# A reordered prologue: earlier input loads, low weights by TensorE, response stores from ScalarE's queue

## The chip, the cores and the metric

The kernel runs on one core of a Trainium2 chip. The metric is the device time of one execution in microseconds (us). TensorE is called PE, VectorE DVE, ScalarE ACT, GpSimd POOL and SyncE SP in the rows, as the profile does.

## The reference, cut to what matters

```python
# x: (B=32, H=64, L=1024)
K = 2 * real(sum_n Ct[h,n] * exp(dtA[h,n] * arange(L)))        # one response of 1024 values per head
y = irfft(rfft(x, 2L) * rfft(K, 2L))[..., :L] + x * D[:, None]   # causal convolution along L
x = x + y * (arange(L) < length[:, None, None])                  # length: one per batch entry
base  = x @ weight.T + bias                                      # weight: (1024, 1024)
delta = (x @ lora_A[labeler]) @ lora_B.T                         # rank 32, lora_A one of 5 per batch entry
x = x + base + 0.5 * delta
```

## The kernel before, in words

The 64 heads are worked on in 16 groups of four heads; a group is 128 tokens (4 heads by 32 batch entries) of 1024 time steps. For a group g the work is, in order:

- *Response.* `phases`, `waves`, `decays` and `powers_of_w` (VectorE, ScalarE, with `phase_parts` on GpSimd) make the factors wave and coef. `sum_states` multiplies them on TensorE, `responses` copies the result to k_raw, `store_k` writes it as rows to DRAM, and `load_t` reads each row back as a 128 x 1024 block in which every partition is shifted by one element (t_raw).
- *Convolution.* `high_blocks` (ScalarE) rounds a t_raw block to t_sb, `low_blocks` (VectorE) keeps what the rounding left. `transpose_x` and `evacuate_x` bring the group's x into place, `low_u` (GpSimd) makes its low part. `convolve(g, h)` is the chain of matmuls of one head (L947 to L952). `copy_low_y`, `masked` and `residual` make x1, `high_x1` and `low_x1` split it.
- *Projection.* `second(g, j, part)` multiplies x1 by the weights, in three parts of columns (L966 to L968; part 0 also has lora_A's 160 columns). `choose_ax`, `transpose_ax` and `evacuate_ax` pick a token's own lora_A result, `update(g, part)` (L989) adds lora_B and the bias, and `finish` copies the part out.

Every matmul operand is split into a high and a low half, so a product takes three matmuls. So the weights, too, are wanted as wt_h and wt_l. Once, in the prologue, each of the eight 128-row blocks W0 to W7 of weight is loaded (`load_w`, into memory that other buffers use later), transposed into PSUM by `transpose_w`, copied to wt_h by `high_w` on ScalarE and subtracted to wt_l by `low_w` on VectorE (L867). A block's place in PSUM is `p_w[ob]`; three places are used in turn, all of them parts of p_out and p_conv, which `second` and `convolve` write later. `has_low(ob)` makes TensorE wait until a place is free.

The order is written out by hand: each engine has its own list of steps and waits on semaphores of the others. In the prologue the lists mix the weights' and lora's preparation with groups 0 to 3; then `pipeline` runs step(1) to step(15). In step(g) TensorE does `second(g)`, group g+1's convolution and `sum_states(g+3)`; SyncE's queue issues nearly all transfers, each behind the waits ahead of it.

## Time and profile before

| | |
|---|---|
| median of 3 runs | 442.64 us (441.65 to 443.96) |
| the profiled execution, its own time | 442.01 us |
| its span, first to last instruction | 439.9 us |
| TensorE busy, mean granted clock | 396.6 us (90% of the span), 0.972 |
| VectorE, ScalarE, GpSimd busy | 295.8, 208.3, 73.0 us |

The span is the time between the first and the last instruction of one profiled execution; its own time is 2.1 us longer. Busy times of engines overlap. A granted clock of 1.00 is TensorE at 2.4 GHz, 0.50 is 1.2 GHz.

### The profile page before, as it was taken

To read this page: it belongs to the slowest core of one execution; us is meant where nothing else is said; L and a number is where in the kernel's file an instruction comes from. 1 tells how busy PE (TensorE), PEld (TensorE's weight loads), DVE (VectorE), ACT (ScalarE), POOL (GpSimd) and SP (SyncE) were. 2 spreads that over 40 slices of the span, in tenths; PEclk is the share of its full clock that TensorE was granted. 3 is DMA by queue.
4 is the path that set the end of the run, shared out by engine and by line. 5 is a ranking of instruction groups with operands and counts; after the bars stand their busy time and mean duration, and the time that the engine had idled before them with its cause. 6 is when DMAs were issued, how large, how long until landed. Compare 5 with 4: busy or idle time off the path is not lost.

```text
span 439.9 us, 7607 instructions
## 1 busy us (share of the span) xinstructions
PE 396.6 (90%) x2717; PEld 390.0 (89%) x2717; DVE 295.8 (67%) x578; ACT 208.3 (47%) x348; POOL 73.0 (17%) x69
## 2 busy tenths in 40 slices
...
DMA packets 24089, 55.97 MB, mean 127 GB/s; under 512 B 10496, under 2 KB 10760, under 8 KB 24072
## 3 DMA queue, kind: packets, MB, share of 16 engines
...
q10 hardware_dynamic: 276, 0.29, 0.2%
q8 instruction: 11, 0.18, 0.2%
q14 instruction: 6, 0.05, 0.0%
...
## 4 chain that ended last, share of the span: by engine, by line
PE 80%; DVE 4%; ACT 2%; issue 1%; ACTq 0%; DVEq 0%
PE p_out L966 16%; PE p_out L967 15%; PE p_out L968 15%; PE p_conv L950 11%; PE p_conv L952 9%; PE p_conv L947 3%; PE p_conv L948 3%; PE p_conv L932 3%; PE p_out L989 2%; DVE t_sb L685 1%; PE p_k L959 1%; PE p_k L983 1%; DVE wt_l L867 1%; ACT xt L440 0%; ACT L426 0%
## 5 line engine op out<-in xcount | busy, mean ns | idle before, releaser
L966 PE MATMUL p_out<-wt_h,x_h 128*128 128x400 f32 (+1 forms) x384 | 134.3, 350 | 0.0
L967 PE MATMUL p_out<-wt_l,x_h 128*128 128x400 f32 (+1 forms) x384 | 132.5, 345 | 0.0
L968 PE MATMUL p_out<-wt_h,x_l 128*128 128x400 f32 (+1 forms) x384 | 132.1, 344 | 0.0
L952 PE MATMUL p_conv<-u,t_sb 128*128 128x256 f32 (+7 forms) x512 | 121.3, 252 | 0.0
L685 DVE TENSOR_TENSOR t_sb<-t_raw,t_sb 128x1024 fp32r<-128x1024 f32 x64 | 94.6, 1518 | 30.6 <-ACT t_sb L446 30.6
L952 PEld LDWEIGHTS p_conv<-u,t_sb 128*128 128x128 f32 x512 | 98.9, 193 | 0.0
L950 PE MATMUL p_conv<-u,t_sb 128*128 128x384 f32 (+5 forms) x384 | 92.0, 313 | 0.0
L966 PEld LDWEIGHTS p_out<-wt_h,x_h 128*128 128x128 f32 x384 | 73.3, 191 | 0.7
L950 PEld LDWEIGHTS p_conv<-u,t_sb 128*128 128x128 f32 x384 | 73.7, 192 | 0.0
L967 PEld LDWEIGHTS p_out<-wt_l,x_h 128*128 128x128 f32 x384 | 73.2, 191 | 0.0
L968 PEld LDWEIGHTS p_out<-wt_h,x_l 128*128 128x128 f32 x384 | 73.0, 190 | 0.0
L368 POOL TENSOR_TENSOR u<-xt,u 128x1024 fp32r<-128x1024 f32 x16 | 38.4, 2401 | 204.9 <-ACT xt L440 199.5
L446 ACT ACTIVATE t_sb<-t_raw 128x1024 fp32r<-128x1024 f32 x64 | 64.0, 1054 | 0.0
L452 ACT ACTIVATE low_y<-p_conv 128x384 f32<-128x384 f32 x32 | 15.5, 486 | 73.2 <-PE p_conv L952 73.2
L694 DVE TENSOR_TENSOR low_y<-p_conv,low_y 128x384 f32<-128x384 f32 x32 | 17.8, 557 | 42.5 <-ACT low_y L452 42.5
L947 PE MATMUL p_conv<-u,t_sb 128*128 128x256 f32 (+1 forms) x128 | 39.5, 309 | 6.7 <-DVE t_sb L685 5.3
L948 PE MATMUL p_conv<-u,t_sb 128*128 128x256 f32 (+1 forms) x128 | 35.7, 279 | 0.0
L432 ACT ACTIVATE wave<-whole 128x384 f32<-128x384 f32 x16 | 8.4, 526 | 57.3 <-DVE whole L653 57.3
L458 ACT ACTIVATE x_h<-x 128x512 fp32r<-128x512 f32 x32 | 19.5, 633 | 32.9 <-DVE x L709 32.9
L470 ACT ACTIVATE out_sb<-p_out 128x400 f32<-128x400 f32 (+1 forms) x48 | 21.4, 447 | 23.5 <-PE p_out L989 23.5
L354 POOL TENSOR_TENSOR turns_l<-par,powers 128x384 f32<-128x384 f32 x15 | 13.5, 899 | 113.3 <-DVE turns_h L647 79.8
L947 PEld LDWEIGHTS p_conv<-u,t_sb 128*128 128x128 f32 x128 | 25.2, 197 | 7.5 <-issue 7.4
...
## 6 DMA issues: line engine op xcount, KB each, us to landing
...
```

The costliest lines, as they stand in the source:

```text
L368: nc.gpsimd.tensor_tensor(by_head(1), xt[:, j, :, :].rearrange("p k (h b) -> p h k b", h=GH), by_head(0).bitcast(F32), ALU.subtract).then_ ...
L446: nc.scalar.activation(t_sb[:, h, 0, :], t_raw[:, h, ::-1], ACT.Copy).then_inc(s_th, 1)
L458: nc.scalar.activation(x1_h[:, j, half, :], x1[:, half, :], ACT.Copy).then_inc(s_x1h, 1)
L470: nc.scalar.activation(out_sb[:, j, at + skip - AR:at + n - AR], p_out[:, part, skip:n], ACT.Copy).then_inc(s_out, 1)
L685: V.tensor_tensor(t_sb[:, h, 1, :], t_raw[:, h, ::-1], t_sb[:, h, 0, :].bitcast(F32), ALU.subtract).then_inc(s_tl, 1)
L947: T.matmul(o, t_h, u_h, start=(d == 0), stop=False)
L948: T.matmul(o, t_h, u_l, start=False, stop=False)
L950: T.matmul(both[:, :, (d - 2) * B:], t_h, u[:, h, :, 0:n], start=False, stop=False, skip_group_check=True)
L952: last = T.matmul(o, t_l, u_h, start=False, stop=(d == NB - 1))
L966: T.matmul(o, xh, wt_h[:, k, cols], start=(k == 0), stop=False)
L967: T.matmul(o, xh, wt_l[:, k, cols], start=False, stop=False)
L968: return T.matmul(o, xl, wt_h[:, k, cols], start=False, stop=(part == 0 and k == NB - 1))
```

## The change

Only the prologue and step(1) are touched; the steps of the loop stay as they are.

- Loads: the zero padding of the response rows, D and the bias go ahead of W2 in SyncE's queue; lengths and labels go into ScalarE's queue; W3 is issued right behind W2; x input 1 is loaded ahead of group 0's t_raw; W5 follows t_raw, W6 and W7 follow group 1's t_raw. W6 and W7 land in out_sb and x_tok.
- The response rows of groups 0 and 1 are stored from ScalarE's queue.
- For W2 to W5 TensorE subtracts the high half inside PSUM (`leave_low`: a matmul with the negated identity), and ScalarE copies the rest to wt_l; W0, W1, W6 and W7 stay with VectorE's `low_w`.
- W5, W6, W7 and lora_B are transposed later, among the convolutions of groups 0 and 1; 20 transposes that nobody reads stand ahead of `convolve(0, 0)` (`keep_busy`).
- `second(0, 0, 0)` comes before W6; `sum_states(0)` before W2; `sum_states(2)` inside `second(0, 0, 1)`; `sum_states(3)` in step(1) behind `second(1, 1, 0)`. `masked(g, b)` is split by pairs of heads, and in step(1) `choose_ax` goes ahead of `phases`.
- GpSimd makes group 2's low turns into a buffer of their own, ahead of group 0's `low_u`.

The diff, cut and moved left (the body of `masked`, the semaphores and `store_k`'s move are left out):

```diff
-W_HIGH = [0, 1, 2, 3, 4, 5, 7, 6]
-W_LOW = [0, 1, 2, 3, 4, 5, 7, 6]
+W_HIGH = [0, 1, 2, 3, 4, 5, 6, 7]
+W_LOW = [0, 1, 6, 7]
+W_LEFT = [2, 3, 4, 5]
+W_LEFT_LOW = [2, 4, 3, 5]
...
+minus = sb("minus", [P, P], F32R)
+turns_l_2 = sb("turns_l_2", [P, GH, GEN])
-zeros = sb("zeros", [H, P])
+zeros = x1[0:H, 0, :]
-bias_in = sb("bias_in", [NB, P])
+bias_in = mask[0:NB, 0:P // B, :].rearrange("p k b -> p (k b)")
...
 w_raw = [*(t_raw[:, i, :] for i in range(GH)), w_in[:, 0, :], w_in[:, 1, :],
-         xt[:, 1, :, :].rearrange("p k t -> p (k t)"), out_sb[:, 1, :]]
+         out_sb[:, 1, :], x_tok[:, 0, :]]
...
-p_w = [in_p_out, in_p_conv, in_p_x, in_p_out, in_p_conv, in_p_out, in_p_late, in_p_conv]
+p_w = [in_p_out, in_p_conv, in_p_x, in_p_out, in_p_conv, in_p_late, in_p_conv, in_p_late]
...
     load_x(0, 0)
     load_w(0)
     load_w(1)
+    sp.wait_ge(s_zero, 1)
+    sp.dma_start(bass.AP(k_dram, L, [[ROW, H], [1, P]]), zeros[:, :]).then_inc(s_pad, 16)
+    sp.dma_start(d_bc[:, :], D.partition_broadcast(NA)).then_inc(s_d_in, 16)
+    sp.dma_start(bias_in[:, :], bias.rearrange("(k p) -> k p", p=P)).then_inc(s_bias_in, 16)
     sp.wait_ge(s_x_in[0], 16)
     load_w(2)
-    sp.dma_start(d_bc[:, :], D.partition_broadcast(NA)).then_inc(s_d_in, 16)
-    sp.dma_start(bias_in[:, :], bias.rearrange("(k p) -> k p", p=P)).then_inc(s_bias_in, 16)
-    for ob in range(3, NB):
-        sp.wait_ge(s_w_in[ob - 3], 16)
-        load_w(ob)
-    sp.wait_ge(s_zero, 1)
-    sp.dma_start(bass.AP(k_dram, L, [[ROW, H], [1, P]]), zeros[:, :]).then_inc(s_pad, 16)
-    sp.dma_start(len_i[:, :], length.partition_broadcast(P)).then_inc(s_small_in, 16)
-    sp.dma_start(lab_i[:, :], labeler.rearrange("(h b a) -> h b a", h=1, a=1).broadcast_to([GH, B, 1])).then_inc(s_small_in, 16)
+    load_w(3)
+    sp.wait_ge(s_w_in[1], 16)
+    load_w(4)
+    sp.wait_ge(s_w_in[2], 16)
+    load_x(1, 1)
     sp.wait_ge(s_pad, 16)
-    store_k(0)
     sp.wait_ge(s_w_tr[GH - 1], 1)
     load_t(0)
+    load_w(5)
     for r in range(LABELERS):
         sp.dma_start(a_raw[:, :, r * R:(r + 1) * R],
                      lora_A[r, :, :].rearrange("(k p) r -> p k r", p=P)).then_inc(s_a_in, 16)
     sp.dma_start(b_raw[:, :, :], lora_B.rearrange("(k p) r -> p k r", p=P)).then_inc(s_b_in, 16)
-    load_x(1, 1)
-    store_k(1)
     load_t(1)
+    load_w(6)
+    load_w(7)
+    load_x(3, 1)
+    sp.wait_ge(s_w_tr[7], 1)
     load_x(2, 0)
-    load_x(3, 1)
-    store_k(2)
+    store_k(sp, 2)
     load_t(2)
     load_x(4, 0)
-    store_k(3)
+    store_k(sp, 3)
     store_out(0, 0)
     pipeline(sp, step)
     for j in range(2):
...
-    def phase_parts(g):
-        wait(pool, s_turns, g)
-        nc.gpsimd.tensor_tensor(turns_l[:, :, :], times(1, g), exponents(), ALU.mult).then_inc(s_prod_l, 1)
+    def phase_parts(g, into=turns_l):
+        if into is turns_l:
+            wait(pool, s_turns, g)
+        nc.gpsimd.tensor_tensor(into[:, :, :], times(1, g), exponents(), ALU.mult).then_inc(s_prod_l, 1)
...
     pool.wait_ge(s_coef, 1)
     phase_parts(1)
+    phase_parts(2, turns_l_2)
     pool.wait_ge(s_phase, 2)
     low_u(0, 0)
-    pool.wait_ge(s_al, 1)
-    phase_parts(2)
     low_u(1, 1)
     phase_parts(3)
     step(0, 0, 0)
...
         finish(g, j, pair, 2)
+    def low_w(ob):
+        cols = slice(AR + ob * P, AR + (ob + 1) * P)
+        act.wait_ge(s_w_left, W_LEFT.index(ob) + 1)
+        nc.scalar.activation(wt_l[:, :, cols], p_w[ob], ACT.Copy).then_inc(s_w_la, 1)
     def high_w(ob):
         cols = slice(AR + ob * P, AR + (ob + 1) * P)
         act.wait_ge(s_w_tr[ob], 1)
         nc.scalar.activation(wt_h[:, :, cols], p_w[ob], ACT.Copy).then_inc(s_w_h, 1)
...
     act.dma_start(log_dt_bc[:, :], log_dt.partition_broadcast(P)).then_inc(s_dt_in, 16)
+    act.dma_start(len_i[:, :], length.partition_broadcast(P)).then_inc(s_small_in, 16)
+    act.dma_start(lab_i[:, :], labeler.rearrange("(h b a) -> h b a", h=1, a=1).broadcast_to([GH, B, 1])).then_inc(s_small_in, 16)
     act.wait_ge(s_zero, 1)
...
+    nc.scalar.activation(minus[:, :], ident[:, :], ACT.Copy, scale=-1.0).then_inc(s_minus, 1)
     act.wait_ge(s_par_l, 1)
     for h in range(GH):
...
+    store_k(act, 0)
     high_w(2)
     high_w(3)
-    high_w(4)
+    low_w(2)
+    high_blocks(0, 0)
     waves(1)
+    high_blocks(0, 1)
     act.wait_ge(s_bias_tr, 1)
     nc.scalar.activation(bias_p[:, :], p_bias, ACT.Copy).then_inc(s_bias, 1)
-    high_w(5)
-    high_blocks(0, 0)
-    high_blocks(0, 1)
+    high_w(4)
+    high_blocks(0, 2)
+    store_k(act, 1)
+    low_w(4)
+    high_blocks(0, 3)
+    low_w(3)
+    act.wait_ge(s_wave, 2)
+    copy_low_y(0, 0)
     act.wait_ge(s_a_in, 16 * LABELERS)
     nc.scalar.activation(wt_h[:, :, 0:AR], a_raw[:, :, :], ACT.Copy).then_inc(s_ah, 1)
-    high_blocks(0, 2)
-    high_blocks(0, 3)
+    high_w(5)
     act.wait_ge(s_b_in, 16)
     nc.scalar.activation(b_rep[:, :, 0:3:2, :].bitcast(F32R), b_raw[:, :, :].unsqueeze(2).broadcast_to([P, NB, 2, R]),
                          ACT.Copy).then_inc(s_bh, 1)
-    act.wait_ge(s_bias, 1)
     nc.scalar.activation(b_rep[:, :, 3, 0].bitcast(F32R), bias_p[:, :], ACT.Copy).then_inc(s_bh, 1)
-    act.wait_ge(s_wave, 2)
-    copy_low_y(0, 0)
+    copy_low_y(0, 1)
+    high_blocks(1, 0)
+    high_x1(0, 0)
+    evacuate_x(1, 1)
+    low_w(5)
     act.wait_ge(s_b_tr, 1)
-    nc.scalar.activation(b4[:, :].rearrange("p (k o) -> p k o", o=P), in_p_out, ACT.Copy).then_inc(s_b4, 1)
-    copy_low_y(0, 1)
-    high_x1(0, 0)
-    act.wait_ge(s_w_tr[6], 1)
-    evacuate_x(1, 1)
-    high_blocks(1, 0)
+    nc.scalar.activation(b4[:, :].rearrange("p (k o) -> p k o", o=P), in_p_conv, ACT.Copy).then_inc(s_b4, 1)
     high_blocks(1, 1)
-    high_w(7)
+    high_w(6)
     high_blocks(1, 2)
     high_blocks(1, 3)
-    high_w(6)
+    copy_low_y(1, 0)
+    high_w(7)
+    evacuate_ax(0)
     decays(2)
-    copy_low_y(1, 0)
-    evacuate_ax(0)
     waves(2)
     copy_low_y(1, 1)
-        V.tensor_tensor(flat(turns_h), flat(turns_h), flat(turns_l), ALU.add).then_inc(s_turns, 1)
+        V.tensor_tensor(flat(turns_h), flat(turns_h), flat(turns_l_2 if isinstance(g, int) and g == 2 else turns_l),
+                        ALU.add).then_inc(s_turns, 1)
...
     def step(g, j, pair):
-        if known(g + 3, 0, GROUPS):
+        if isinstance(g, int) and g == 1:
+            choose_ax(g)
             phases(g + 3)
-        choose_ax(g)
+        else:
+            if known(g + 3, 0, GROUPS):
+                phases(g + 3)
+            choose_ax(g)
         if known(g + 3, 0, GROUPS):
...
     responses(0)
     low_w(0)
     low_w(1)
+    dve.wait_ge(s_small_in, 32)
+    V.tensor_copy(len_f[:, :], len_i[:, :])
+    n_l = do(V.tensor_copy(lab_f[:, :], lab_i[:, :]))
     phases(1)
-    low_w(2)
-    low_w(3)
-    low_w(4)
-    low_w(5)
     low_blocks(0, 0)
     powers_of_w(1)
     low_blocks(0, 1)
     responses(1)
     low_blocks(0, 2)
     low_blocks(0, 3)
-    dve.wait_ge(s_small_in, 32)
-    V.tensor_copy(len_f[:, :], len_i[:, :])
-    n_l = do(V.tensor_copy(lab_f[:, :], lab_i[:, :]))
+    after(n_l)
+    dve.wait_ge(s_bias_tr, 1)
+    V.tensor_scalar(half_hot[:, :], five[:, :], lab_f[:, 0:1], 0.5, ALU.is_equal, ALU.mult)
+    n_l = do(V.tensor_tensor(mask[:, :, :], len_f[:, :].unsqueeze(1).broadcast_to([P, NB, B]),
+                             time_f[:, :].unsqueeze(2).broadcast_to([P, NB, B]), ALU.is_gt))
+    after(n_l)
+    masked(0, 0)
+    dve.wait_ge(s_ah, 1)
+    V.tensor_tensor(wt_l[:, :, 0:AR], a_raw[:, :, :], wt_h[:, :, 0:AR].bitcast(F32), ALU.subtract).then_inc(s_al, 1)
     dve.wait_ge(s_bh, 2)
     V.tensor_tensor(b_rep[:, :, 1, :], b_raw[:, :, :], b_rep[:, :, 0, :], ALU.subtract).then_inc(s_bl, 1)
     V.tensor_tensor(b_rep[:, :, 3, 1], bias_p[:, :], b_rep[:, :, 3, 0], ALU.subtract).then_inc(s_bl, 1)
-    after(n_l)
-    V.tensor_scalar(half_hot[:, :], five[:, :], lab_f[:, 0:1], 0.5, ALU.is_equal, ALU.mult)
-    n_l = do(V.tensor_tensor(mask[:, :, :], len_f[:, :].unsqueeze(1).broadcast_to([P, NB, B]),
-                             time_f[:, :].unsqueeze(2).broadcast_to([P, NB, B]), ALU.is_gt))
-    dve.wait_ge(s_ah, 1)
-    V.tensor_tensor(wt_l[:, :, 0:AR], a_raw[:, :, :], wt_h[:, :, 0:AR].bitcast(F32), ALU.subtract).then_inc(s_al, 1)
-    after(n_l)
-    masked(0)
+    masked(0, 1)
     residual(0, 0)
     low_x1(0, 0)
     low_blocks(1, 0)
     low_blocks(1, 1)
-    low_w(7)
+    choose_ax(0)
+    low_w(6)
     low_blocks(1, 2)
     low_blocks(1, 3)
-    choose_ax(0)
-    low_w(6)
     phases(2)
     powers_of_w(2)
+    low_w(7)
+    masked(1, 0)
+    masked(1, 1)
+    residual(1, 1)
     responses(2)
-    masked(1)
-    residual(1, 1)
     low_x1(1, 1)
     phases(3)
     powers_of_w(3)
...
     def step(g, j, pair):
         second(g, j, 0)
+        if isinstance(g, int) and g == 1:
+            sum_states(3)
         if known(g + 1, 0, GROUPS):
             convolve(g + 1, 0)
             convolve(g + 1, 1)
...
         pe.wait_ge(s_w_in[ob], 16)
         for k in range(NB):
-            last = T.transpose(p_w[ob][:, k, :], w_raw[ob][:, k * P:(k + 1) * P], ident[:, :])
+            last = T.matmul(p_w[ob][:, k, :], w_raw[ob][:, k * P:(k + 1) * P], ident[:, :], is_transpose=True,
+                            start=(k % 4 == 0), stop=True, skip_group_check=True)
             if k == ob:
                 last = T.matmul(p_w[ob][:, k, :], ident[:, :], ident[:, :], start=False, stop=True, skip_group_check=True)
         last.then_inc(s_w_tr[ob], 1)
+    def keep_busy(n):
+        for _ in range(n):
+            T.transpose(p_ax_t, ident[:, :], ident[:, :])
     def has_low(ob):
-        pe.wait_ge(s_w_l, W_LOW.index(ob) + 1)
+        if ob in W_LEFT:
+            pe.wait_ge(s_w_la, W_LEFT_LOW.index(ob) + 1)
+        else:
+            pe.wait_ge(s_w_l, W_LOW.index(ob) + 1)
+    def leave_low(ob):
+        pe.wait_ge(s_w_h, W_HIGH.index(ob) + 1)
+        for k in (0, NB // 2):
+            last = T.matmul(p_w[ob][:, k:k + NB // 2, :], minus[:, :],
+                            wt_h[:, k:k + NB // 2, AR + ob * P:AR + (ob + 1) * P], start=False, stop=True,
+                            skip_group_check=True)
+        last.then_inc(s_w_left, 1)
...
-    sum_states(0)
     pe.wait_ge(s_bias_in, 16)
     T.transpose(p_bias, bias_in[:, :], ident[0:NB, 0:NB]).then_inc(s_bias_tr, 1)
     has_low(0)
     transpose_w(3)
+    pe.wait_ge(s_minus, 1)
+    leave_low(2)
     has_low(1)
     transpose_w(4)
-    has_low(3)
-    transpose_w(5)
+    leave_low(3)
+    keep_busy(20)
+    has_low(2)
     convolve(0, 0)
     sum_states(1)
+    leave_low(4)
     convolve(0, 1)
     has_low(4)
     convolve(0, 2)
+    has_low(3)
+    pe.wait_ge(s_bias, 1)
+    transpose_w(5)
     convolve(0, 3)
-    has_low(5)
+    leave_low(5)
+    transpose_x(1, 1, 1)
+    pe.wait_ge(s_cm, 2)
     pe.wait_ge(s_bl, 2)
     for k in range(NB):
-        last = T.transpose(in_p_out[:, k, :], b_rep[:, k, :, :].rearrange("p a r -> p (a r)"), ident[:, :])
+        last = T.transpose(in_p_conv[:, k, :], b_rep[:, k, :, :].rearrange("p a r -> p (a r)"), ident[:, :])
     last.then_inc(s_b_tr, 1)
-    transpose_x(1, 1, 1)
-    pe.wait_ge(s_cm, 2)
-    transpose_w(7)
+    pe.wait_ge(s_al, 1)
+    second(0, 0, 0)
     pe.wait_ge(s_b4, 1)
     transpose_w(6)
-    pe.wait_ge(s_al, 1)
-    second(0, 0, 0)
     convolve(1, 0)
+    has_low(5)
+    transpose_w(7)
     convolve(1, 1)
     transpose_ax(0)
-    has_low(7)
+    has_low(6)
     convolve(1, 2)
     convolve(1, 3)
     update(0, 0)
-    sum_states(2)
-    has_low(6)
-    second(0, 0, 1)
+    has_low(7)
+    second(0, 0, 1, lambda: sum_states(2))
     update(0, 1)
     transpose_x(2, 0, 2)
     second(0, 0, 2)
     update(0, 2)
-    sum_states(3)
     pipeline(pe, step)
```

## Rows read from the trace of the kernel before

**Rows 1.** Stretches A:B of us: length, PE busy (instructions), granted clock, DMA share, GB/s.

```profile
0.00:102.39 102.39, 69.50 (x467) 0.92 0.53 159
28.00:35.00 7.00, 2.40 (x10) 0.63 0.94 301
...
196.21:400.00 203.79, 203.79 (x1413) 1.00 0.38 125
```

**Rows 2.** TensorE's timeline: start, us, line, count, idle time before and releaser.

```profile
13.57 1.97 PE L932 MATMUL p_conv<-ident,x_tok 128*128 128x128 f32 x8 [7.54 <-DMA x_tok<-in_x]
...
20.61 0.55 PE L1024 MATMUL p_conv<-ident,t_raw 128*128 128x128 f32 x3 [0.84 <-ACT xt L440]
...
21.86 0.44 PE L959 MATMUL p_k<-wave,coef 128*32 128x32 f32 x8
...
24.06 0.66 PE L1024 MATMUL p_out<-ident,t_raw 128*128 128x128 f32 x4 [1.61 <-DVE wt_l L867]
...
36.48 0.55 PE L947 MATMUL p_conv<-u,t_sb 128*128 128x256 f32 x1 [3.60 <-DVE t_sb L685]
...
40.73 0.39 PE L947 MATMUL p_conv<-u,t_sb 128*128 128x256 f32 x1
...
42.77 0.26 PE L952 MATMUL p_conv<-u,t_sb 128*128 128x32 f32 x1
...
55.13 0.41 PE L966 MATMUL p_out<-wt_h,x_h 128*128 128x384 f32 x1
...
59.21 0.34 PE L968 MATMUL p_out<-wt_h,x_l 128*128 128x384 f32 x1
...
73.36 0.44 PE L959 MATMUL p_k<-wave,coef 128*32 128x32 f32 x8 [1.98 <-DVE coef L668]
...
87.54 0.44 PE L959 MATMUL p_k<-wave,coef 128*32 128x32 f32 x8 [2.00 <-DVE coef L668]
...
102.24 0.35 PE L989 MATMUL p_out<-b,ax4t 128*128 128x224 f32 x1
```

**Rows 3.** Stretches behind two gaps of TensorE, columns as in rows 1.

```profile
74.10:77.50 3.40, 3.40 (x12) 0.52 0.15 53
87.90:91.20 3.30, 3.30 (x13) 0.50 0.08 34
```

**Rows 4.** VectorE's timeline.

```profile
20.43 0.29 DVE L668 TENSOR_TENSOR coef<-by_re,by_im 128x128 f32<-128x128 f32 x1
...
22.80 1.21 DVE L867 TENSOR_TENSOR wt_l<-p_out,wt_h 128x1024 fp32r<-128x1024 f32 x1
...
73.84 0.28 DVE L678 COPY k_raw<-p_k 32x128 f32<-32x128 f32 x1 [0.53 <-PE p_k L959]
```

**Rows 5.** SyncE's queue: when a transfer was issued and how long issuing took.

```profile
25.68 0.37 SPq L278 DMA_DIRECT2D k_rows<-k_raw  x1
27.21 1.77 SPq L285 DMA_DIRECT2D t_raw<-k_rows  x4
```

**Rows 6.** VectorE's low blocks (L685), 25 to 100 us: min, median, max in ns.

```profile
L685 DVE TENSOR_TENSOR t_sb<-t_raw,t_sb x12: 1208/1219/2580, 35.1 to 90.8; 128x1024 fp32r<-128x1024 f32 x12
```

**Rows 7.** The t_raw loads (L285), first 100 us, from issue to landing.

```profile
DMA to landing us min/median/max: 4.0/6.8/11.4
```

**Rows 8.** ScalarE's timeline.

```profile
33.84 1.99 ACT L446 ACTIVATE t_sb<-t_raw 128x1024 fp32r<-128x1024 f32 x2
...
41.15 1.27 ACT L540 ACTIVATE wt_h<-a_raw 128x1280 fp32r<-128x1280 f32 x1 [5.32 <-DMA a_raw<-in_L_cond_lora_A]
...
51.08 0.48 ACT L452 ACTIVATE low_y<-p_conv 128x384 f32<-128x384 f32 x1
...
62.89 1.28 ACT L426 ACT_TABLE_LOAD   x1
64.18 1.18 ACT L426 ACTIVATE decay<-powers,par 128x96 f32<-128x96 f32 x4
...
71.21 0.52 ACT L432 ACTIVATE wave<-whole 128x384 f32<-128x384 f32 x1 [2.71 <-DVE whole L653]
```

More of the change, by code:

```diff
@@ L172, in build @@
         s_w_l = sem("s_w_l")
+        s_w_la = sem("s_w_la")
+        s_w_left = sem("s_w_left")
+        s_minus = sem("s_minus")
         s_a_in = sem("s_a_in")
@@ L268, in store_last, with store_k @@
                           out_sb[2 * i * B:(2 * i + 2) * B, g % 2, start:end]).then_inc(s_store[g % 2], 16)
+        def store_k(eng, g):
+            eng.wait_ge(s_k_d, g + 1)
+            eng.dma_start(bass.AP(k_dram, GH * g * ROW, [[Q, NA], [ROW, GH], [1, Q]]), k_raw[:, :, :]).then_inc(s_k_dram, 16)
         @block.sync
@@ L274, in load_x @@
                 sp.dma_start(x_tok[:, j, :], x[:, bass.ds(GH * g, GH), :].rearrange("b h t -> h b t")).then_inc(s_x_in[j], 16)
-            def store_k(g):
-                sp.wait_ge(s_k_d, g + 1)
-                sp.dma_start(bass.AP(k_dram, GH * g * ROW, [[Q, NA], [ROW, GH], [1, Q]]), k_raw[:, :, :]).then_inc(s_k_dram, 16)
             def load_t(g):
@@ L304, in step @@
                 if known(g + 3, 0, GROUPS):
-                    store_k(g + 3)
+                    store_k(sp, g + 3)
                 store_out(g, j)
@@ L351, in _ @@
         def _(pool):
-            def phase_parts(g):
-                wait(pool, s_turns, g)
-                nc.gpsimd.tensor_tensor(turns_l[:, :, :], times(1, g), exponents(), ALU.mult).then_inc(s_prod_l, 1)
+            def phase_parts(g, into=turns_l):
+                if into is turns_l:
+                    wait(pool, s_turns, g)
+                nc.gpsimd.tensor_tensor(into[:, :, :], times(1, g), exponents(), ALU.mult).then_inc(s_prod_l, 1)
                 pool.wait_ge(s_prod_l, g)
-                nc.gpsimd.tensor_tensor(turns_l[:, :, :], turns_l[:, :, :],
+                nc.gpsimd.tensor_tensor(into[:, :, :], into[:, :, :],
                                         offset[:, :].unsqueeze(1).broadcast_to([P, GH, GEN]), ALU.add).then_inc(s_turns_l, 1)
@@ L685, in low_blocks @@
                 V.tensor_tensor(t_sb[:, h, 1, :], t_raw[:, h, ::-1], t_sb[:, h, 0, :].bitcast(F32), ALU.subtract).then_inc(s_tl, 1)
-            def masked(g):
-                wait(dve, s_x1h, 2 * g)
-                wait(dve, s_x1l, 2 * g)
-                for b in range(2):
-                    dve.wait_ge(s_low_y, 2 * g + b + 1)
-                    heads = slice(2 * b, 2 * b + 2)
-                    V.tensor_tensor(low_y[:, heads, :], p_conv[:, heads, 2 * B:W_], low_y[:, heads, :],
-                                    ALU.add).then_inc(s_y, 1)
-                    V.tensor_tensor(x1[:, 0:2, :].rearrange("p k (h b) -> p h k b", h=GH)[:, heads, :, :],
-                                    p_conv[:, heads, 0:2 * B].rearrange("p h (k b) -> p h k b", k=2),
-                                    mask[:, 0:2, :].unsqueeze(1).broadcast_to([P, 2, 2, B]), ALU.mult).then_inc(s_c0, 1)
-                    dve.wait_ge(s_y, 2 * g + b + 1)
-                    V.tensor_tensor(x1[:, 2:, :].rearrange("p k (h b) -> p h k b", h=GH)[:, heads, :, :],
-                                    low_y[:, heads, :].rearrange("p h (k b) -> p h k b", k=NB - 2),
-                                    mask[:, 2:, :].unsqueeze(1).broadcast_to([P, 2, NB - 2, B]), ALU.mult).then_inc(s_cm, 1)
@@ new lines, in masked @@
+            def masked(g, b):
+                if b == 0:
+                    wait(dve, s_x1h, 2 * g)
+                    wait(dve, s_x1l, 2 * g)
+                dve.wait_ge(s_low_y, 2 * g + b + 1)
+                heads = slice(2 * b, 2 * b + 2)
+                V.tensor_tensor(low_y[:, heads, :], p_conv[:, heads, 2 * B:W_], low_y[:, heads, :],
+                                ALU.add).then_inc(s_y, 1)
+                V.tensor_tensor(x1[:, 0:2, :].rearrange("p k (h b) -> p h k b", h=GH)[:, heads, :, :],
+                                p_conv[:, heads, 0:2 * B].rearrange("p h (k b) -> p h k b", k=2),
+                                mask[:, 0:2, :].unsqueeze(1).broadcast_to([P, 2, 2, B]), ALU.mult).then_inc(s_c0, 1)
+                dve.wait_ge(s_y, 2 * g + b + 1)
+                V.tensor_tensor(x1[:, 2:, :].rearrange("p k (h b) -> p h k b", h=GH)[:, heads, :, :],
+                                low_y[:, heads, :].rearrange("p h (k b) -> p h k b", k=NB - 2),
+                                mask[:, 2:, :].unsqueeze(1).broadcast_to([P, 2, NB - 2, B]), ALU.mult).then_inc(s_cm, 1)
```

4 lines of the change are left out of this document (3 added, 1 removed).

## Prediction

> **What bounds the kernel now.** I read the page first (TensorE, PE, is its busiest engine), then the stretches, then PE's own timeline. Over 203.8 us of the steady loop PE has no gap at the full granted clock, but in the first 102.39 us it works only 69.50 [rows 1]. So 32.9 us of PE idle time lie ahead of the steady loop and none inside it. A step there is the same list of matmuls in both kernels, so what counts is when PE gets through group 0's leftovers and the start of group 1. As the mark I take the start of `update(1, 0)` (the L989 matmul) in step(1): 102.24 now [rows 2]. Everything after that, the tail included, should move with it unchanged.
>
> PE's timeline shows what ends each gap [rows 2]. W block 3 (24.06) waits for VectorE's low weights. `convolve(0,0)` waits 3.60 for t_sb, whose blocks are loaded only after the first response store and W3's transposes. `sum_states(2)` waits 1.98 and `sum_states(3)` 2.00 for coef. Last, the granted clock: after each of these two 2 us gaps a stretch of about 3.3 us runs at half, 1.2 GHz instead of 2.4 [rows 3], so each costs about 1.65 us more.
>
> **The change, step by step.** Durations are those of before; I walk the new queues with them.
>
> *Start.* `sum_states(0)` is put ahead of W2's eight transposes (20.61 to 21.86 [rows 2]). Its coef is done at 20.72, so it goes at 20.75, VectorE's `responses(0)` and `low_w(0)` come about 1.05 earlier (22.80 becomes 21.75 [rows 4]), and W3's transposes run from 23.0 to 24.3 (a block takes 1.25, as W2 did). The first response store goes out of ScalarE's queue at about 21.8 instead of 25.68 on SyncE's [rows 5], so `load_t(0)` waits for W3 alone: 24.35 instead of 27.21, 2.85 earlier. The two small input loads, the negated identity and the zero padding go into time in which ScalarE and PE wait for their inputs (PE's first block of work is at 13.57 [rows 2]); I cost them at nothing, and at half a microsecond each, like the issues of rows 5, if that cover is gone. The second buffer for the low turns adds no instruction; it lets GpSimd make group 2's early, of which nothing on the path is late.
>
> *Low weights.* Four blocks move from VectorE (1.21 each [rows 4]) to two 512-column matmuls on PE and one ScalarE copy. Nearest row: the 24 matmuls of 384 columns from 55.13 to 59.55 [rows 2] take 0.18 each, so a block costs about 0.5 at the full clock, 1.0 at half, nothing where PE waits anyway. With `leave_low(2)`, W4, `leave_low(3)` and the 20 extra transposes (0.125 each: W2's block is ten such instructions) PE stands free at about 29.1.
>
> *First convolution.* A t_raw block lands 4.0 us after issue at best, 6.8 in the median [rows 7]. I take 4.0, since nothing else is queued here: 28.4. ScalarE's copy takes 1.0 [rows 8], VectorE's subtraction 1.2 to 2.6 [rows 6]; GpSimd's `low_u(0)` runs beside it, so I take nearly the longer. `convolve(0,0)` starts at about 31.3, not 36.48. PE has then been idle for 2.2 us, longer than the gaps after which the clock fell, so I take a stretch at 1.2 GHz: 3.9 us (36.48 to 40.73, less 0.4 for the sum between) instead of 2.3 (40.73 to 43.03 [rows 2]), or 2.1 where the next follows at once. The Trainium skill has a rule that speaks against the 20 transposes ("TensorE: Matmul & The Clock Gate", Part 4): the full clock does not engage for transposes. The rows disagree: eight transposes take 1.97 from 13.57, and after some 6 us of little else eight take 1.25 with the identity matmul among them [rows 2].
>
> The other three convolutions follow without a long stop, each behind its low block, W5's transposes between: `convolve(0,3)` ends at about 43.6.
>
> *A and B.* lora_A reached ScalarE at 41.15 [rows 8], 13.9 after `load_t(0)` was issued. The same list starts 2.85 earlier with W5's 0.52 MB ahead of it (1.7 at the 301 GB/s of 28 to 35 us [rows 1]): about 40.0. ScalarE then has 3.1 us of copies (1.27 for A, 1.0 for W5, 0.8 for B) before `copy_low_y(0,1)`: 43.1. So `convolve(0,3)` decides, by half a microsecond. From that copy (51.08 [rows 8]) to the first `project` (55.13) it was 4.05 before; I take 3.9: `second(0,0,0)` starts at 47.5 instead of 55.13.
>
> *The new order.* `second` 4.3, W6 1.2, `convolve(1,0)` 2.1, W7 1.2, `convolve(1,1)` 2.1: the last ends at 58.3. Here a new wait lies. ScalarE's list behind it is `copy_low_y(1,0)` 0.5, W7's copy 1.0, `evacuate_ax` 0.3, a table load 1.28, `decays(2)` 1.18, a second table load 1.28: 63.8. From the start of `waves(2)` to coef's first matmul it was 2.15 (71.21 to 73.36 [rows 2, 8]), and VectorE's `low_w(7)` comes on top, 1.2: 67.1. `second(0,0,1)` now has to wait for it, as W7 lies in the PSUM that `second` writes. PE has done its two convolutions and `update(0,0)` by 63.0 and stands idle for about 4 us. I take 66.9 (instructions on one engine overlap by about 0.1). The skill would make this worse: its page "ScalarE: Activation LUTs" (What ACT_TABLE_LOAD costs) counts 1.38 of drain to each table load, an estimate of 2.8 more, by which the time would be 435.3. In rows 8 the load at 62.89 ends at 64.17 and `decays` starts at 64.18, so nothing is added.
>
> *The sum.* Before, PE started this part at 73.36 (with `sum_states(2)`, now inside `second`): 6.5 earlier. Next, `sum_states(3)` had a 2.00 gap. VectorE and ScalarE took 13.7 from `responses(2)` to it (73.84 [rows 4] to 87.54 [rows 2]); from 66.9 that makes 80.6, and with the first low block of group 2 81.8. PE, which now does group 1's whole `second` first, asks at about 83. So the 2.0 are gained, with 1 us to spare. And of the two stretches at 1.2 GHz one goes (1.65); the other comes behind the new gap. 6.5 + 2.0 + 1.65 = 10.1 us. Span 439.9 - 10.1 = 429.8; the profiled execution took 442.01, 2.1 more than its span, so 431.9, and the median shown is 0.63 above that: **432.5**.
>
> **The rivals.**
>
> *The clock holds* at both places, 31.3 and 66.9. The first is worth 0.9 (the rest of its 1.6 is covered by lora_A), the second 1.6, nearly all of which the 81.8 lets through: 430.0. Against it: both gaps are longer than those of rows 2 after which it fell.
>
> *The transfers come late.* If t_raw lands after the median 6.8 us of rows 7 instead of 4.0, everything from `convolve(0,0)` on is 2.8 later: 435.3. lora_A has 0.5 to spare and passes on the rest, at 3 us late 435.0. At the 11.4 maximum of rows 7 it would be 439.9. For it: x input 1 is loaded just before and can still lie in the same queue.
>
> *Transposes don't keep the clock.* Then W3 to the 20 transposes run at 1.2 GHz and PE is free only at about 35.0, 3.7 after `convolve(0,0)` could start: 436.2. The 1.25 of W2 speaks against it. This is the skill's rule above, worked out in rows.
>
> *Slower: the clock stays down.* PE works in bursts from 31 to 63. While it stays at 1.2 GHz, each convolution costs 1.7 more, each W block 1.2 and each `second` 4.3: four convolutions, three blocks of transposes, `second(0,0,0)`, W6, W7 and two more convolutions add 6.8 + 3.6 + 4.3 + 2.4 + 3.4 = 20.5. It decides once 10 us of this stick, which is when the clock is still low at the start of `second(0,0,0)`; held to the end of `convolve(1,1)` it gives about 450, allowing 2 for gaps that hide it. For it: rows 1 show a granted mean of 0.63 from 28 to 35, before the first convolution. Against it: the clock came back between `convolve(0,0)` and `convolve(0,1)` [rows 2], and here four follow closely.
>
> **How the numbers follow.** Forecast 0.56 (own range 430.8 to 434.5), clock holds 0.12, late transfers 0.18, transposes 0.05, clock stays down 0.04; 0.05 for stops I don't see that eat most of the gain. Half a per cent, 2.2 us, is about what can be told from no change. The first four are faster, 0.91; the unseen stops are within it, 0.05; 0.04 is slower. The range goes from the clock case with 1.5 us to spare to late transfers with both of their parts late: 428.5 to 438.5.
>
> **What would show it.** `load_t(0)` issued near 24.4; `convolve(0,0)` near 31.3, at half clock; lora_A's copy near 40; `second(0,0,0)` near 47.5; one PE gap of some 4 us ahead of `second(0,0,1)`, ended by VectorE's wt_l; no gap at `sum_states(3)`; the mark near 92. I am wrong if a gap of more than 2 us stands elsewhere after 31, if the steady loop shows gaps, or if what lies behind the mark gets longer.

## The result and the profile after

| | before | after |
|---|---|---|
| median of 20 runs each, us | 443.01 (441.55 to 449.85) | 441.39 (439.04 to 448.35) |
| ratio of the runs, 95% interval | | 0.9939 [0.9911, 0.9968] |
| profiled execution: span, own time, us | 439.9, 442.01 | 437.1, 439.15 |
| mean granted clock, share of full | 0.972 | 0.982 |

The change gains 0.6%. Ratios and their intervals, here and below, are of the fast runs alone. Of the 10.1 us that were forecast the profiled execution shows 2.8. It is also one of the shortest of its runs, by 2.2 us under their median; the first experiment shows why.

The stretches of the kernel after, for TensorE, answer to [rows 1, 3] (start:end, length, PE busy with its instructions, granted clock, DMA share, GB/s):

```profile
0.00:97.72 97.72, 71.20 (x495) 0.95 0.53 155
35.60:38.90 3.30, 3.30 (x17) 0.51 1.13 350
69.90:76.60 6.70, 5.43 (x18) 0.50 0.01 2
99.00:122.50 23.50, 22.08 (x156) 1.00 0.49 159
191.50:395.00 203.50, 203.50 (x1411) 1.00 0.39 128
```

The idle time ahead of the mark fell from 32.9 to 26.5 us, and the late loop has no gap, as before. But 99 to 122.5 has a hole of 1.42 in what was a full loop, and there are still two stretches at half clock. In the second PE works 5.43 us at half, in those of rows 3 it was 3.3 to 3.4.

TensorE's timeline, against [rows 2]:

```profile
15.99 1.97 PE L959 MATMUL p_conv<-ident,x_tok 128*128 128x128 f32 x8 [7.80 <-DMA x_tok<-in_x]
...
22.13 0.44 PE L986 MATMUL p_k<-wave,coef 128*32 128x32 f32 x8
...
24.80 0.66 PE L1055 MATMUL p_out<-ident,t_raw 128*128 128x128 f32 x4 [0.29 <-DVE wt_l L895]
...
27.99 2.35 PE L1064 MATMUL p_k<-ident 128*128 128x128 f32 x20
35.49 0.37 PE L974 MATMUL p_conv<-u,t_sb 128*128 128x256 f32 x1 [5.15 <-DVE t_sb L708]
...
51.85 0.41 PE L993 MATMUL p_out<-wt_h,x_h 128*128 128x384 f32 x1 [1.17 <-DVE x_l L737]
...
66.81 0.35 PE L1017 MATMUL p_out<-b,ax4t 128*128 128x224 f32 x1
71.17 0.70 PE L993 MATMUL p_out<-wt_h,x_h 128*128 128x400 f32 x1 [4.02 <-DVE wt_l L895]
...
88.53 0.44 PE L986 MATMUL p_k<-wave,coef 128*32 128x32 f32 x8
...
97.57 0.37 PE L1017 MATMUL p_out<-b,ax4t 128*128 128x224 f32 x1
...
118.26 0.30 PE L1011 MATMUL p_k<-ident,ax 128*128 128x128 f32 x1 [1.42 <-DVE ax L751]
```

The first block comes 2.4 later than before, where no change was forecast. `convolve(0,0)` (35.49) comes 1.0 earlier, not 5.2, and waits 5.15. The gap of 4.02 ahead of `second(0,0,1)` is the one forecast, and `sum_states(3)` (88.53) has none. The mark is at 97.57 instead of 92.1.

The queues of SyncE (first fence, against [rows 5]) and ScalarE (second) say what came late; the third is the first response store alone, from issue to landing:

```profile
20.19 0.63 SPq L286 DMA_DIRECT2D x_tok<-in_x  x1
28.74 1.78 SPq L293 DMA_DIRECT2D t_raw<-k_rows  x4
```

```profile
1.19 0.44 ACTq L521 DMA_DIRECT2D len_i<-in_itok_B  x1
1.67 1.14 ACTq L522 DMA_DIRECT2D lab_i<-in_itok_B  x1
...
23.64 0.36 ACTq L280 DMA_DIRECT2D k_rows<-k_raw  x1
...
33.03 1.06 ACT L455 ACTIVATE t_sb<-t_raw 128x1024 fp32r<-128x1024 f32 x1 [4.94 <-DMA t_raw<-k_rows]
```

```profile
DMA to landing us min/median/max: 5.0/5.0/5.0
```

W3's transposes end at 26.1, but `load_t(0)` goes out at 28.74: the response store, 23.64 plus 5.0, landed after them. From `load_t(0)` to ScalarE's copy it takes 4.3 (33.03); 4.0 to the landing was forecast. The transfer of t_raw was not late; what it waits for was.

### The profile page after: what moved, and what is told of

Read it like the earlier page. It is cut to its first block, busy times and chain, and to the rows that moved or that the text cites. A ratio compares the mean times of both kernels' runs of the same rounds, so it can differ in the third digit from the quotient of the medians.

```text
span 437.1 us, 7664 instructions
## 1 busy us (share of the span) xinstructions
PE 398.6 (91%) x2745; PEld 391.7 (90%) x2745; DVE 290.2 (66%) x574; ACT 212.2 (49%) x353; POOL 72.6 (17%) x69
## 4 chain that ended last, share of the span: by engine, by line
PE 74%; DVE 5%; DMA 3%; ACT 3%; issue 1%; SPq 0%; DVEq 0%; ACTq 0%
PE p_out L993 15%; PE p_out L994 14%; PE p_out L995 14%; PE p_conv L977 11%; PE p_conv L979 8%; PE p_conv L974 3%; PE p_conv L975 3%; DMA t_raw<-k_rows 3%; PE p_conv L959 2%; PE p_out L1017 2%; DVE t_sb L708 1%; PE p_k L986 1%; ACT L435 1%; PE p_k L1011 1%; DVE x_l L737 0%
## 5 line engine op out<-in xcount | busy, mean ns | idle before, releaser
L708 DVE TENSOR_TENSOR t_sb<-t_raw,t_sb 128x1024 fp32r<-128x1024 f32 x64 | 93.5, 1496 | 36.1 <-ACT t_sb L455 36.0
L977 PE MATMUL p_conv<-u,t_sb 128*128 128x384 f32 (+5 forms) x384 | 92.1, 313 | 0.0
```

Of the source, the lines that this page charges most:

```text
L708: V.tensor_tensor(t_sb[:, h, 1, :], t_raw[:, h, ::-1], t_sb[:, h, 0, :].bitcast(F32), ALU.subtract).then_inc(s_tl, 1)
L977: T.matmul(both[:, :, (d - 2) * B:], t_h, u[:, h, :, 0:n], start=False, stop=False, skip_group_check=True)
```

## The experiments

Theory after the result: four losses, each with its own cause. (1) The two tiny loads of `length` and `labeler`, now first in ScalarE's queue, hold up the large ones behind them. (2) x input 1 stands in the way of the response store. (3) The gap ahead of `convolve(0,0)` costs the clock. (4) Behind the mark, a transfer sets the pace. Rivals: the store's new queue is slow, the clock is lost anyway, VectorE's list is the bound.

All edits are to the changed kernel, and its second profile (a0) is the control. The positions of the runs stand in one table behind them. Where the interval of a time is about a per cent wide, the argument rests on the positions in the trace and not on the time.

**The changed kernel again (a0_after_again).**

> The changed kernel once more. Theory: part of the missing gain differs from execution to execution, because PE's gaps decide anew whether the granted clock falls; then a second profile shows the same order with one or two more stretches at 1.2 GHz (mean clock 0.974 instead of 0.982) and a span 1.6 to 3 us longer than 437.1. Rival: the profile of 437.1 is the ordinary case, and the span comes back within 1 us of it.

Measured: 441.19 (ratio 0.9928 [0.9880, 0.9975]). Up to `convolve(0,0)` (35.60, behind a gap of 5.70) the two profiles agree within 0.8. Then the granted clock differs:

```profile
35.00:45.00 10.00, 9.40 (x47) 0.52 0.87 212
```

Here PE works 9.40 us at about half clock, in the profile after 3.3, at the same place in the same program; `second(0,0,0)` comes at 54.47 instead of 51.85. The runs sort the same way: of the 20 of the kernel after, the five with a mean granted clock of 0.981 or 0.982 took 439.04 to 440.30 us, all others 440.45 or more. So the clock goes with most of the 2 us between the shortest runs and the median. It is not all that varies: the two profiles are 4.0 us apart, and 1.4 of that lies behind PE's last matmul (12.3 to the end of the span, 10.9 in the profile after).

**The tiny loads late (a1_small_late).**

```
 ScalarE queue:  - load len_i, lab_i
 SyncE queue:      load_w(4)
                 + load len_i, lab_i
```

> Only the loads of lengths and labels leave ScalarE's queue and stand behind W4 in SyncE's. Theory: these two small loads hold up every transfer from 4.0 to 6.5 us; without them c_in lands near 4.5 instead of 7.3, PE's first transposes start near 13.6 instead of 15.99, and everything up to the mark comes 2.4 earlier, span about 434.7. Rival: the zero padding, D and bias loads behind W1 make x0 late; then the first transposes stay at 16 and the span within 1 us of the changed kernel.

Measured: x input 0 at 13.08 instead of 15.48. The share of the DMA engines and what they moved from 4 to 8 us, first of the kernel after, then of this one:

```profile
4.00:6.00 2.00, 0.46 (x2) 1.00 0.92 25
6.00:8.00 2.00, 0.32 (x2) 1.00 0.55 156
```

```profile
4.00:6.00 2.00, 0.92 (x4) 1.00 0.60 127
6.00:8.00 2.00, 0.00 (x0) 1.00 1.04 248
```

For two microseconds the engines are 0.92 busy and move 25 GB/s, and x input 0 is behind that. In all changed kernels that load the two elsewhere, PE starts on x input 0 at 12.69 to 13.53, in all others at 15.48 to 16.10. Cause (1) is shown. But the gain stops at the store, which now lands after 6.5 and sends `load_t(0)` out at 28.04, 1.0 earlier than in the control. In this kernel 20 to 22 us shows a share of 0.06 at 15 GB/s, and x input 1, issued at 17.32 behind the tiny loads, moves at 0.14 to 0.30 only from 22 to 28 us. 439.07.

**x input 1 behind lora_B (a2_x1_late).**

```
 -  load_x(1, 1)                # ahead of load_t(0), with the wait for W2 before it
    ... load_t(0), W5, lora_A, lora_B
 +  load_x(1, 1)
    load_t(1)
```

> Only x input 1 is issued late, behind lora_B and ahead of group 1's blocks. Theory: the first response store took 5.0 us to land because x input 1 was moving; without it the store lands in 1.5, load_t(0) is issued right behind W3's transposes near 26.2 instead of 28.74 and convolve(0,0) starts near 33 instead of 35.49; x input 1 then lands near 47, so second(0,0,0) may gain only 0 to 2.5 (51.85 to 49.4). Rival: ScalarE's queue itself makes the store slow; then it still lands after 5 us and load_t(0) stays at 28.7.

Measured: the store, still on ScalarE's queue, lands after 1.5, and `load_t(0)` goes out at 25.89, where W3's transposes end. So the queue is not slow by itself; what else is in flight makes the store late. The price is paid later: `transpose_x(1, 1)` waits 7.80 for x input 1, and `second(0,0,0)` comes at 55.20. 443.92.

**VectorE's `low_w(7)` first (a3_low7_first).**

```
    phases(2)
 +  low_w(7)
    powers_of_w(2)
 -  low_w(7)
```

> Only low_w(7) goes ahead of powers_of_w(2) in VectorE's list. Theory: the 4.0 us gap ahead of second(0,0,1) is low_w(7) standing behind a wait for waves(2); it now runs at 65.6 to 66.8, second(0,0,1) starts near 67.2 instead of 71.17, the clock does not fall there, and the mark comes up to 6 us earlier; VectorE's way to sum_states(3) then lets through about 4: span near 433 to 434. Rival: VectorE and ScalarE decide anyway; a gap of 4 us or more appears at sum_states(3) or transpose_ax, and the span stays within 1 us of the changed kernel.

Measured: the 4 us gap is gone, `update(0, 1)` comes at 73.77 instead of 81.06, and the gain of 7.3 (1.0 of it was there at `second(0,0,0)` already) is given back at `sum_states(3)`, which now waits for coef. PE stands for 2.0 around it, 1.27 ahead and 0.74 behind. The stretches of this kernel there:

```profile
84.00:86.50 2.50, 0.75 (x11) 1.00 0.50 195
86.50:97.30 10.80, 10.80 (x55) 0.53 0.52 145
```

A hole (1.75 of it in the first stretch), then 10.8 us at about half clock, which cost about 5: the mark is at 99.56 as against 99.97. The forecast 4 us gap was thus a loss only in part: half of what PE does not wait there it waits some 16 us later, and in this execution the clock took the rest. 440.56, which tells nothing from the control's 441.19.

**No transposes to fill in (a5_no_keep), and 64 of them (a6_keep_64).**

```
 -  keep_busy(20)               # in one kernel
 -  keep_busy(20)               # in the other
 +  keep_busy(64)
```

> The 20 transposes of keep_busy are left out; nothing else changes. Theory (the gap of about 5 us behind them costs the clock anyway, with or without them): convolve(0,0) starts at the same 33 to 35.6 at half clock, the time stays at 441 within 1. Rival (the transposes hold the clock): without them the stretch at 1.2 GHz begins sooner and lasts longer into the convolutions, second(0,0,0) comes 2 to 3 later, and the time is 443 to 444.

> keep_busy with 64 transposes instead of 20, which fill PE's time from 28 to about 35.5, where t_sb arrives. Theory (the clock falls because of the gap ahead of convolve(0,0), and transposes hold it): convolve(0,0) starts near 35.6 at full clock, its 16 matmuls take 2.3 instead of 3.9, second(0,0,0) comes near 50.2 instead of 51.9 to 54.5, and the time is 437.5 to 439.5 instead of 441.2. Rival (transposes do not hold the clock): the granted clock is half behind them all the same, and the time stays at 441 within 1.

Measured without: a gap of 9.05 (in this execution the store landed after 7.2), half clock behind it (0.50 from 36.8 to 40.0 us), 441.96, ratio 0.9966 [0.9923, 1.0008], which tells nothing from the control's. With 64 (the transposes themselves, their stretch, then the four convolutions):

```profile
27.15 7.15 PE L1064 MATMUL p_k<-ident 128*128 128x128 f32 x64
```

```profile
27.20:34.20 7.00, 7.00 (x65) 1.00 0.71 202
34.90:45.00 10.10, 10.07 (x88) 1.00 1.06 235
```

The clock stays at 2.4 GHz through 7 us of nothing but transposes, and `convolve(0,0)` starts with it. `second(0,0,0)` comes at 49.72, and the runs lie within 1.2 us of each other: 437.81 to 438.99, all below the shortest of the ten without transposes (440.34, same chip and hour). The ratios do not separate the two as clearly; their intervals overlap. The Trainium skill ("TensorE: Matmul & The Clock Gate", Part 4: PE-mode transpose) has it that the full clock does not engage for transposes. This trace does not agree: the clock is full when the f32 transposes begin and stays full through 64 of them back to back, 0.112 us each (7.15 in all), and the measurement decides. Whether they would raise a clock that is down, no run here shows. Cause (3) is shown.

**x input 1 ahead of W2, with the tiny loads late (b1_x1_early), and with `low_w(7)` first and 44 transposes as well (b4_early_low7_keep).**

```
 +  load_x(1, 1)
    load_w(2)
```

> The two tiny loads stand on SyncE's queue behind W4 as in a1_small_late, and x input 1 is loaded right after x input 0 has landed, ahead of W2, instead of behind W4. Theory (the response store landed late because x input 1 shared its DMA engines): x input 1 is done before the store is issued near 21, the store lands in 1.5 to 2.5 us, load_t(0) goes out at 24 to 25.5 instead of 28, convolve(0,0) starts at 31 to 32, second(0,0,0) near 48.5, second(0,0,1) near 67.5, and the time is 436 to 437. Rival one (a store on ScalarE's queue is late by itself): load_t(0) stays near 28 and the time near 439. Rival two (x input 1 only moves the jam): W2 or W3 lands late and PE's first blocks wait instead; the time is 438 to 441.

> The edits of b1_x1_early, those of a3_low7_first (VectorE does low_w(7) ahead of the powers of waves(2)), and keep_busy with 44 transposes, up to about 31, in one kernel. Theory (each loss is one of its own, and they add): x input 0 at 13, load_t(0) near 24.5, convolve(0,0) near 31 at full clock, second(0,0,0) near 47, second(0,0,1) near 62 without the wait for wt_l; then a gap at sum_states(3) as in a3, which gives back 1 to 5. Time 432 to 436. Rival (what is won ahead of group 1 is given back at VectorE and ScalarE, which have the same list to do before step(1)): no better than b1, 436 to 438.

Measured: the jam only moves, as the second rival said, and costs more than its 438 to 441. W2 lands at 25.7 (PE waits 4.51 for it), `load_t(0)` goes out at 30.70, 442.11. The other kernel has the same wait (4.79), but holds the clock at `convolve(0,0)` and loses no time at wt_l: 437.81.

**x input 1 in four pieces (c1_x1_heads).**

```
 -  load_x(1, 1)
 +  for h in range(GH):
 +      sp.dma_start(x_tok[h*B:(h+1)*B, 1, :], x[:, GH+h, :])
```

> The changed kernel with x input 1 loaded by four DMAs of one head each, at the same place in SyncE's queue. Theory (the load in one piece works on a quarter of the DMA engines for five microseconds and the response store waits there for its turn): the four pieces use all engines, x input 1 is done in about 2, the store lands in 1.5 to 2.5 instead of 5.0, load_t(0) goes out at 26 to 26.5 (W3's transposes end at 26.1) instead of 28.7, convolve(0,0) starts near 33 instead of 35.5, and second(0,0,0) near 49.5 if the granted clock is half for 3 us from there, 52 if it is for 10. Time 438 to 440. Rival (a store on ScalarE's queue is slow by itself): load_t(0) stays at 28.5 to 29 and the time at 441.

Measured: the store lands after 3.5, `load_t(0)` goes out at 25.58, `convolve(0,0)` starts at 32.21, 3.4 earlier than in the control, and waits 2.46. 438.44, ratio 0.9868 [0.9807, 0.9929]. (Only rows up to 50 us are used.) Loaded in one piece, in the kernel after, x input 1 moves from 22 to 28 us at a DMA share of 0.21 to 0.30 and 74 to 111 GB/s; the share falls to 0.01 behind 28.0, and the store lands at 28.6. In four pieces 20 to 24 us, while it is under way, shows 0.90 and 0.73. Cause (2) is shown, by this kernel and by the one with x input 1 late. The Trainium skill says why one piece is slow ("DMA: Bandwidth & Descriptors", Rules for kernel authors): an access pattern whose outermost dimension is short, here the four heads, confines a transfer to at most that many engines. Four of 16 are a share of 0.25, which the trace agrees with: 0.25 from 12 to 16 us of the kernel after, while x input 0 is still on its way.

**All of it (c2_best), and without `low_w(7)` first (c3_no_low7).**

```
    load_w(2)
 +  load len_i, lab_i
    load_w(3)
 +  x input 1 in four pieces
    load_w(4)
    ...
 +  keep_busy(36)               # instead of 20
 +  low_w(7) first              # c2 only
```

> SyncE's queue in the order W2, the two tiny loads, W3, x input 1 by heads, W4; low_w(7) ahead of the powers of waves(2); keep_busy with 36 transposes. Theory (x input 0 late, store late, clock lost ahead of convolve(0,0), wait for wt_l: four losses, each removed here): x input 0 at 13, load_t(0) near 24.5, convolve(0,0) near 31 at full clock, second(0,0,0) near 46, second(0,0,1) near 60.5 without a wait; a gap of about 2 at sum_states(3) is left and 1 to 2 in step(2). Time 431 to 435. Rival (VectorE's and ScalarE's list ahead of step(1) gives the gain back): 435 to 438.

> As c2_best, but low_w(7) behind the powers of waves(2), as in the changed kernel. Theory (the wait for wt_l is a loss of its own, in part given back at sum_states(3)): a gap of 4 ahead of second(0,0,1) with a stretch at half clock behind it, 2 to 4 slower than c2_best: 434 to 438. Rival (the wait costs nothing that is not given back): the same time as c2_best within 0.7.

Measured: 434.59 and 436.14. In the second, every position from `second(0,0,0)` to the mark lies within 0.9 of the forecast (table). In the first, 81 to 96 us runs at a granted clock of 0.55 in the profile, behind the same 2.0 around `sum_states(3)`. Its runs reach from 431.80 to 437.78: the three with a mean granted clock of 0.983 or more took up to 433.96, the three below from 435.22 on. What the order gains goes with the clock in each execution.

**What holds PE behind the mark.** In c4_sum2_keep `sum_states(2)` stands ahead of the wait for wt_l (with the 64 transposes); in d1_resp3 and d2_resp3_low7 `responses(3)` stands between the low blocks of group 2 (with the edits of c3 and of c2).

```
    # c4: TensorE                     # d1, d2: VectorE
 +  sum_states(2)                     low_blocks(2, 0)
    has_low(7)                        low_blocks(2, 1)
 -  second(..., sum_states(2))     +  responses(3)
 +  second(0, 0, 1)                   low_blocks(2, 2)
                                      low_blocks(2, 3)
                                   -  responses(3)
```

> As a6_keep_64, with sum_states(2) ahead of the wait for wt_l instead of inside second(0,0,1). Theory (VectorE stands 2.26 for sum_states(2) inside second, and that makes the gap at transpose_ax(2) in step(2)): VectorE does not wait for it, responses(2) comes some 5 earlier, the gap in step(2) shrinks from 1.5 to under 0.5, and the time is 1 to 1.5 less than that of a6_keep_64. Rival (another wait stands behind it there, such as for t_raw(3)): the same time as a6_keep_64 within 0.7.

> As c3_no_low7, with VectorE's responses(3) between the low blocks 1 and 2 of group 2 instead of behind all four. Theory (the gap at transpose_ax(2) in step(2) is set by t_raw of group 3, whose load waits for responses(3), so PE ran ahead of the transfers): store_k(3) and load_t(3) go out about 2.3 earlier, counted from the mark update(1,0); the gap of 1.54 shrinks to under 0.4; from the mark to the last matmul 327.2 to 327.7 instead of 328.8 (before: 326.9); time 434.5 to 435.5. Rival (VectorE's own list of 13 us up to choose_ax(2) is the bound, whenever the blocks land): the gap stays above 1.2 and the time at that of c3.

> As c2_best, with the same move of responses(3). Theory: no gap in step(2), the 2.0 at sum_states(3) stays, with a stretch at half clock behind it in some executions: 431.5 to 434.5. Rival: as in d1_resp3, with the time of c2_best, 434.6.

Measured for c4: VectorE no longer waits for `sum_states(2)`, and `responses(2)` comes at 73.35, 1.1 earlier and not 5, with PE 0.8 later than in the kernel with 64 transposes alone. But the gap in step(2) is still 0.98 and the last matmul is at 424.11 as against 423.89. The theory falls in the main. The time, 437.06, is less than 438.75; in the two profiles the difference lies behind PE's last matmul (10.8 and 12.3 to the end), where the edit changes nothing, so that it is the edit's is not shown.

What d1 is about is this line of the kernel after: ScalarE waits for group 3's t_raw. VectorE then stands 1.05 for ScalarE's block (0.20 before), and `choose_ax(2)`, which PE waits for in the gap of 1.42, comes later in VectorE's list.

```profile
103.61 1.06 ACT L455 ACTIVATE t_sb<-t_raw 128x1024 fp32r<-128x1024 f32 x1 [0.74 <-DMA t_raw<-k_rows]
```

Measured for d1: `store_k(3)` goes out 8.1 ahead of the mark instead of 5.8 (c3), ScalarE no longer waits there, and the gap all but closes. `load_t(3)` itself goes out no earlier (4.2 ahead of the mark; 4.4 in c3), as it waits 2.8 for the store to land; but its blocks land after 7.9 to 9.2 us instead of 10.5 to 11.4. Why they land sooner is not taken apart; the 512 KB of group 0's output, issued right behind the store, had gone ahead by as much as the store. The first line is PE at `transpose_ax(2)`; the other fence has the stretches up to the mark, at `convolve(0,0)`, behind the 4 us gap, and in the loop:

```profile
112.42 0.30 PE L1013 MATMUL p_k<-ident,ax 128*128 128x128 f32 x1 [0.25 <-DVE ax L751]
```

```profile
0.00:93.03 93.03, 69.14 (x511) 0.98 0.57 165
33.30:45.00 11.70, 11.65 (x100) 1.00 1.00 242
67.40:71.20 3.80, 3.74 (x13) 0.58 0.00 0
95.00:120.00 25.00, 24.75 (x172) 1.00 0.45 153
```

433.12 with runs from 433.02 to 433.57, ratio 0.9751 [0.9681, 0.9822]. Cause (4) is shown: in the kernel after, PE had come forward and group 3's responses, stored and loaded back, had not. From the mark to the last matmul it is 327.5 (before 326.9, c3 328.8). With `low_w(7)` first as well it is 432.57 (430.09 to 440.18), 0.9718 [0.9659, 0.9776]; no positions are read for it. Both beat the two given kernels; between them the intervals don't decide.

Positions in us (x0: PE's first transpose of x input 0; load_t(0): when it is issued; conv(0,0), s000, s001: starts of `convolve(0,0)`, `second(0,0,0)` and `second(0,0,1)`; last: PE's last matmul), and times:

| kernel | x0 | load_t(0) | conv(0,0) | s000 | s001 | mark | last | median | ratio |
|---|---|---|---|---|---|---|---|---|---|
| forecast | 13.57 | 24.35 | 31.3 | 47.5 | 66.9 | 92.1 | 419.1 | 432.5 | |
| before | 13.57 | 27.21 | 36.48 | 55.13 | 73.73 | 102.24 | 429.16 | 443.01 | 1 |
| after | 15.99 | 28.74 | 35.49 | 51.85 | 71.17 | 97.57 | 426.20 | 441.39 | 0.9939 |
| a0, again | 15.48 | 29.04 | 35.60 | 54.47 | 73.78 | 99.97 | 428.83 | 441.19 | 0.9928 |
| a1, tiny loads late | 13.08 | 28.04 | 34.72 | 51.18 | 70.50 | 96.85 | 425.61 | 439.07 | 0.9869 |
| a2, x1 late | 16.04 | 25.89 | 32.63 | 55.20 | 74.50 | 100.47 | 429.23 | 443.92 | 1.0023 |
| a3, low_w(7) first | 15.96 | 28.81 | 35.40 | 53.49 | 68.62 | 99.56 | 426.45 | 440.56 | 0.9916 |
| a5, no transposes | 15.86 | 30.19 | 36.81 | 55.06 | 74.38 | 100.44 | 429.22 | 441.96 | 0.9966 |
| a6, 64 transposes | 15.96 | 28.32 | 34.93 | 49.72 | 69.04 | 95.04 | 423.89 | 438.75 | 0.9915 |
| b1, x1 early | 12.69 | 30.70 | 37.73 | 54.11 | 73.43 | 99.85 | 428.61 | 442.11 | 0.9976 |
| b4, b1 + low_w(7) + 44 | 13.03 | 30.10 | 36.85 | 51.65 | 66.79 | 93.89 | 422.59 | 437.81 | 0.9929 |
| c1, x1 in pieces | 15.83 | 25.58 | 32.21 | 50.07 | | | | 438.44 | 0.9868 |
| c2 | 13.53 | 26.87 | 33.78 | 48.56 | 63.70 | 96.22 | 424.67 | 434.59 | 0.9794 |
| c3 | 12.88 | 26.07 | 32.96 | 47.76 | 67.08 | 92.98 | 421.75 | 436.14 | 0.9872 |
| c4 | 16.10 | 29.20 | 35.69 | 50.52 | 69.84 | 95.93 | 424.11 | 437.06 | 0.9853 |
| d1 | 12.75 | 26.48 | 33.35 | 48.15 | 67.46 | 92.88 | 420.36 | 433.12 | 0.9751 |
| d2 | | | | | | | | 432.57 | 0.9718 |

Each ratio is to runs of before on the same chip in the same hour (medians 442.61 to 444.97), so ratios compare better across rows than medians.

## Why the prediction was wrong

It said faster, which holds, and 10.1 us, of which 2.8 came in the profile. The missing 7.3 by place: 4.3 up to the start of `second(0,0,1)`, 1.2 from there to the mark, 1.7 behind the mark, 0.15 in the tail (10.9 for 10.74). The other 1.6 of the 8.9 between the medians is that the profiled execution was a short one; it goes mostly with the clock, as the first experiment shows.

**The step that failed first** is "so `load_t(0)` waits for W3 alone: 24.35". It went out at 28.74. Two terms were missing, both costed at nothing:

- "The two small input loads ... go into time in which ScalarE and PE wait for their inputs." That looked at the engines. What they took time from was the transfers: x input 0 came 2.4 late, and with it W3's transposes 1.8. The bound of half a microsecond was that of the issue on the queue, not of what the transfer does to the one behind it.
- The store was counted as landed before W3, without a look at what else was under way. x input 1, which the same diff puts just ahead of it, made it 5.0 instead of 1.5 long. This is the larger of the two: with the tiny loads late alone `load_t(0)` gained 1.0 on the control, with x input 1 in four pieces alone 3.5. The rival "transfers come late" named x input 1, but put the delay on t_raw's landing, which was 4.3 (4.0 forecast), and not on the store ahead of it.

**The clock.** A stretch at half clock at `convolve(0,0)` was forecast, and came. Its length was taken from rows 3 as if it were fixed; it was 3.3 in one execution and 9.4 in another, and the second stretch held 5.4 of work at half instead of 3.3. This is the 1.2 ahead of the mark, and goes with most of what the median lies above the profile. "The clock stays down" was priced at 20.5 us of lost work; what happened is its small form.

**"Everything after that, the tail included, should move with it unchanged"** failed by 1.7 from the mark to the last matmul. Rows 1 show that PE had no gap there, not how near the next wait was. Responses of group 3 come from VectorE's list, which had moved by 0.7 (91.25 for 91.95) where PE had moved by 4.7.

**What held.** The low weights on PE (25.87 to 26.42 for `leave_low(2)`, 0.55) and the 20 transposes (2.35) cost what was said. lora_A was no bound: its copy at 43.87 waited for nothing. From `second(0,0,0)` to `second(0,0,1)` it took 19.32 in the profile after (forecast 19.4), with the new gap of 4.02, ended by wt_l; the table load on the way ended at 65.52 and `decays(2)` started at 65.53, with nothing added between. `sum_states(3)` had no gap. With the four causes removed, the second only in part, d1 runs the forecast's list of positions within 0.8 from `second(0,0,0)` to the mark, and takes 433.12 for the forecast 432.5. Part of that is a cancellation: its store still takes 4.9, with W4 in flight, so `load_t(0)` goes out 2 late (26.48), and its clock holds at `convolve(0,0)`, which the forecast had not counted on.
